# The slot table made by one-hot products on TensorE, and the first tiles in two banks

### What does this kernel compute?

```python
xn = _layernorm(x)                      # x: (4, 1024, 256)
y = mamba(xn, fwd) + flip(mamba(flip(xn), bwd))      # state scan over 1024 steps, E=512, N=16
# the ffn: a second norm, a router, two experts of eight for each token
top_v, top_i = jax.lax.top_k(logits, K)
slot = jnp.where(pos < C, experts * C + pos, E * C)
buf = jnp.zeros((E * C + 1, D)).at[slot].set(xf[tokens])
h = silu(g) * u ; yb = h @ w3           # per expert, C = 1280 slots
out.at[tokens].add(yb[slot] * weights)
return x + y + out
```

### Which lines change?

The table is built in PSUM. A slot's number is split into a row (slot divided by 80) and a column. For each of 16 turns of four token tiles, DVE makes a one-hot matrix of the row (128x512) and of the column (128x320), the latter multiplied by the token number on DVE and by the weight on GpSimd; TensorE adds the products of both, 64 matmuls, in one bank (ps_a0). DVE then puts blanks where nothing was added, and one DMA writes the table. The first unit's tiles alternate between ps_x and ps_a1 and between two buffers for u2, and softplus has a buffer of its own. The order of the prologue on every engine and of the DMA queue is new; the copy of x to the output is issued earlier.

```diff
+        in_row = [tiles_of(view(bm[i // 2], TG * P), TG) for i in range(4)]
+        to_add = [tiles_of(view(hm, TG * 2 * SR), TG) for _ in range(2)]
+        hit = [tiles_of(view(t, TG * SR), TG) for t in tg]
+        ps_tab = ps_a[0]
+
+        def first_x(ps):
+
+            return (ps_x, ps_a[1])[ps % 2]
+
+        def first_u(ps):
+
+            return (u2[:, :, :], ygT[:, :].rearrange("p (e t) -> p e t", e=ET))[ps % 2]
+
+        sp0 = sz[:, :].rearrange("p (e t) -> p e t", e=ET)
...
-            store_blank()
+            store_turned(1)
             load_x(6)
+            load_x(7)
+            store_turned(2)
+            store_rows(0)
+            store_zero(out)
             store_zero(xf_d)
             load_expert(0)
-            load_x(7)
-            store_zero(out)
-            store_turned(1)
-            store_turned(2)
-            store_rows(0)
+            store_rows(1)
             load_expert(1)
+            load_base(0)
+            store_turned(3)
+            store_b(0, 0, 0)
+            store_rows(2)
             load_expert(2)
-            store_turned(3)
+            store_turned(4)
+            store_rows(3)
             load_expert(3)
-            store_b(0, 0, 0)
-            store_rows(1)
-            store_rows(2)
-            store_turned(4)
             store_turned(5)
-            store_turned(6)
-            store_rows(3)
-            store_b(0, 1, 1)
             load_w(1)
             load_expert(4)
             load_expert(5)
             store_rows(4)
+            load_base(1)
+            store_taps(1, taps1)
+            store_b(0, 1, 1)
+            store_turned(6)
+            first_pro()
+            store_taps(0, taps)
+            store_b(0, 2, 2)
+            store_turned(7)
+            store_rows(5)
             load_expert(6)
-            store_rows(5)
+            store_table()
+            store_rows(6)
             load_expert(7)
-            store_b(0, 2, 2)
-            store_rows(6)
+            store_rows(7)
             store_b(0, 3, 3)
-            store_taps(0, taps)
-            store_taps(1, taps1)
+            first_rows()
             first_bbc()
...
-            def scatter(part):
-
-                eng.wait_ge(s_blank, 16)
-                eng.wait_ge(s_slot, part + 1)
-                eng.wait_ge(s_entry, part + 1)
-                for t in range(part * TILES // SCATTERS, (part + 1) * TILES // SCATTERS):
-                    for k in range(2):
-                        eng.indirect_dma_start(table_d, bass.IndirectOffsetOnAxis(ap=slot_sc[:, k, t:t + 1], axis=0),
-                                               entry[:, k, t, :], None, bounds_check=SLOTS - 1, oob_is_err=False)\
-                           .then_inc(s_scat[part], 16)
+            def weights(half, k):
+
+                for j in range(HT // TG):
+                    n, t0 = (half * 2 + k) * (HT // TG) + j, half * HT + j * TG
+                    eng.wait_ge(s_hit, n + 1)
+                    if n >= 2:
+                        eng.wait_ge(s_added, n - 1)
+                    eng.tensor_tensor(to_add[n % 2][:, :, SR:2 * SR], hit[n % 2],
+                                      wt[:, k, t0:t0 + TG].rearrange("p (t a) -> p t a", a=1).broadcast_to([P, TG, SR]),
+                                      ALU.mult).then_inc(s_weight, 1)
 
             make_taps(0, taps)
-            scatter(0)
-            scatter(1)
+            weights(0, 0)
+            weights(0, 1)
             make_taps(1, taps1)
+            weights(1, 0)
+            weights(1, 1)
...
             root(0, 0)
             normed(0)
@@ -951,73 +990,66 @@
             root(1, 1)
             normed(1)
             normed(2)
+            turned(1)
             root(2, 0)
-            turned(1)
-            xi_out(0, 0)
-            conv_first(0)
+            first_xi(0)
+            first_conv(0)
             normed(3)
-            tanh_conv(0)
+            turned(2)
+            first_tanh(0)
             root(3, 1)
-            turned(2)
-            proj_out(0)
             second(0)
+            second(1)
             turned(3)
+            first_proj(0)
+            first_c(0)
             root(4, 2)
-            c_out(0, 0, 0)
-            second(1)
             normed(4)
-            softplus_abs(0)
-            softplus_exp(0)
+            normed(5)
+            first_xi(1)
+            turned(4)
+            first_conv(1)
+            normed(6)
             exp_of(0)
-            normed(5)
-            softplus_log(0)
-            normed(6)
-            turned(4)
             second(2)
-            xi_out(0, 1)
-            conv_first(1)
+            second(3)
+            first_tanh(1)
+            turned(5)
+            first_softplus(0)
             normed(7)
+            turned(6)
+            turned(7)
             root(5, 2)
+            second(4)
+            first_proj(1)
+            second(5)
+            first_c(1)
+            first_xi(2)
             y_init(0, 0, 0, None)
-            turned(5)
-            tanh_conv(1)
-            turned(6)
-            proj_out(1)
-            second(3)
-            turned(7)
+            exp_of(1)
+            first_conv(2)
+            first_softplus(1)
             make_negA(0)
-            c_out(0, 1, 1)
-            exp_of(1)
-            second(4)
-            xi_out(0, 2)
-            softplus_abs(1)
-            softplus_exp(1)
-            softplus_log(1)
-            conv_first(2)
+            second(6)
+            first_tanh(2)
+            first_xi(3)
+            first_conv(3)
+            first_proj(2)
             y_init(0, 1, 1, None)
-            tanh_conv(2)
-            proj_out(2)
-            softplus_abs(2)
-            softplus_exp(2)
-            softplus_log(2)
-            second(5)
-            c_out(0, 2, 2)
-            xi_out(0, 3)
-            conv_first(3)
-            second(6)
+            first_softplus(2)
+            first_tanh(3)
+            second(7)
             y_init(0, 2, 2, None)
-            tanh_conv(3)
-            proj_out(3)
-            softplus_abs(3)
-            softplus_exp(3)
-            softplus_log(3)
-            c_out(0, 3, 3)
-            second(7)
+            first_proj(3)
+            first_softplus(3)
+            first_c(2)
+            first_c(3)
+            make_negA(1)
             y_init(0, 3, 3, None)
-            make_negA(1)
             for d in range(2):
                 eng.wait_ge(s_neg[d], 2)
             eng.wait_ge(taps_out, 32)
+            eng.wait_ge(s_table, 1)
...
+            def add_rows_of(half, k):
+
+                for j in range(HT // TG):
+                    n = (half * 2 + k) * (HT // TG) + j
+                    eng.wait_ge(s_in_row, n + 1)
+                    eng.wait_ge(s_token, n + 1)
+                    eng.wait_ge(s_weight, n + 1)
+                    for t in range(TG):
+                        ins = eng.matmul(ps_tab[:, 0:2 * SR], in_row[n % 4][:, t, :], to_add[n % 2][:, t, :],
+                                         start=(n == 0 and t == 0), stop=(n == TURNS - 1 and t == TG - 1))
+                    ins.then_inc(s_added, 1)
...
             turn_group(0)
             logits(0)
-            fold()
             turn_group(1)
             xi_first(0)
             turn_group(2)
-            conv_taps(0, 0, 0, 1, 0)
-            conv_taps(0, 0, 1, 1, 0)
-            proj(0, 0)
+            conv_taps(0, 0, 0, 1, 0, first_x(0))
+            conv_taps(0, 0, 1, 1, 0, first_x(0))
+            fold()
+            turn_group(3)
+            xi_first(1)
+            proj(0, 0, first_x(0), first_u(0))
             logits(1)
-            turn_group(3)
             logits(2)
+            c_turn(0, first_x(0))
             logits(3)
-            c_turn(0)
+            turn_group(4)
             v_in(0, 0)
-            xi_first(1)
-            turn_group(4)
             counts(0)
-            y_start(0, 0, None)
-            conv_taps(0, 1, 0, 1, 0)
+            conv_taps(0, 1, 0, 1, 0, first_x(1))
+            logits(4)
+            conv_taps(0, 1, 1, 1, 0, first_x(1))
             turn_group(5)
-            logits(4)
-            conv_taps(0, 1, 1, 1, 0)
+            add_rows_of(0, 0)
             turn_group(6)
+            add_rows_of(0, 1)
             logits(5)
-            proj(0, 1)
-            c_turn(1)
             turn_group(7)
             logits(6)
             logits(7)
+            proj(0, 1, first_x(1), first_u(1))
+            xi_first(2)
+            c_turn(1, first_x(1))
+            y_start(0, 0, None, first_u(0))
             counts(1)
             v_in(0, 1)
-            xi_first(2)
-            y_start(0, 1, None)
-            conv_taps(0, 2, 0, 1, 0)
-            conv_taps(0, 2, 1, 1, 0)
-            proj(0, 2)
-            c_turn(2)
+            conv_taps(0, 2, 0, 1, 0, first_x(2))
+            conv_taps(0, 2, 1, 1, 0, first_x(2))
+            xi_first(3)
+            add_rows_of(1, 0)
+            proj(0, 2, first_x(2), first_u(2))
```

(191 more changed lines are left out.)

47 lines of the change are left out of this document (20 added, 27 removed).

### What does the profiler show before the change?

One profiled execution on the slowest core, in us unless ns is written; L12 is line 12 of the kernel. 1 busy time (PEld: TensorE's weight loads), 2 busy tenths in 40 slices (PEclk: granted clock), 3 DMA queues, 4 the chain that ended last, 5 costly groups with the idle time before them and its releaser, 6 DMA issues.

```text
span 2375.0 us, 59103 instructions
## 1 busy us (share of the span) xinstructions
PE 2205.7 (93%) x16144; PEld 2028.5 (85%) x16144; DVE 2152.5 (91%) x2862; ACT 1641.5 (69%) x3169; POOL 2058.7 (87%) x1672
## 2 busy tenths in 40 slices
PE   6658899999999999999999999999999999999887
PEld 5558889889988998889888988988898898889776
DVE  7329999999999999999998999999999999999996
ACT  6546777777777777777776777777777777777553
POOL 0758899999999999989898998999999999999985
PEclk8659999999999999999999999999999999999999
DMA  5551212323222232223222222222223222211311
GB/s 191 104 192 60 81 46 52 90 54 79 69 65 65 48 96 52 65 72 85 70 48 71 51 79 72 65 77 60 72 54 89 52 78 72 65 42 36 90 40 20
DMA packets 117366, 170.44 MB, mean 72 GB/s; under 512 B 29171, under 2 KB 104819, under 8 KB 108853
## 3 DMA queue, kind: packets, MB, share of 16 engines
q1 hardware_dynamic: 87412, 138.01, 18.0%
q0 software_dynamic: 29696, 29.45, 9.0%
HBM read 137.56 MB, written 34.03 MB: 72 GB/s over the span
## 4 chain that ended last, share of the span: by engine, by line
PE 51%; DVE 16%; issue 15%; POOL 9%; ACT 6%; DMA 1%; DVEq 1%; ACTq 1%; POOLq 0%; SPq 0%
PE ps_m L1303 12%; PE ps_hT L1389 11%; DVE hy L1718 9%; PE ps_m L1316 9%; PE ps_x L1196 6%; POOL bm L718 6%; DVE hy L1731 4%; PE ps_q L1273 4%; PE ps_x L1206 2%; PE ps_q L1232 2%; DVE tg L1645 1%; POOL out L693 1%; PE ps_q L1265 1%; ACT ps_a L1030 1%; ACT th L864 1%
## 5 line engine op out<-in xcount | busy, mean ns | idle before, releaser
L1731 DVE SCALAR_TENSOR_TENSOR hy<-ps_hT,c_t,hy 128x512 f32<-128x512 f32 x1024 | 744.4, 727 | 48.4 <-PE ps_hT L1389 47.2
L718 POOL TENSOR_TENSOR bm<-duT,big 128x1024 f32<-128x1024 f32 x256 | 666.6, 2605 | 8.6 <-DVE hy L1718 5.2
L718 POOL TENSOR_TENSOR bm<-big 128x1024 f32<-128x1024 f32 x256 | 663.9, 2594 | 6.8 <-DVE hy L1718 3.4
L1389 PE MATMUL ps_hT<-cst,hy 128*128 128x128 f32 x4096 | 630.3, 277 | 38.9 <-DVE hy L1718 35.3
L1303 PE MATMUL ps_m<-xbT,wmoe 128*128 128x160 f32 x4096 | 624.9, 301 | 10.3 <-ACT gs L913 6.1
L1718 DVE TENSOR_TENSOR_SCAN hy<-ps_a,state,bm 128x512 f32<-128x512 f32 x480 | 611.3, 1274 | 4.5 <-ACT ps_a L1030 2.5
L1718 DVE TENSOR_TENSOR_SCAN hy<-ps_a,bm 128x512 f32<-128x512 f32 x480 | 581.8, 1213 | 28.2 <-POOL bm L718 18.2
L1303 PEld LDWEIGHTS ps_m<-xbT,wmoe 128*128 128x128 f32 x4096 | 573.6, 191 | 17.5 <-issue 13.0
L1389 PEld LDWEIGHTS ps_hT<-cst,hy 128*128 128x128 f32 x4096 | 479.8, 142 | 115.2 <-issue 78.2
L1030 ACT ACTIVATE ps_a<-big,negA 128x512 f32<-128x512 f32 x480 | 327.6, 691 | 94.8 <-DVE hy L1718 92.5
L1030 ACT ACTIVATE ps_a<-dT,negA 128x512 f32<-128x512 f32 x480 | 327.1, 691 | 63.3 <-DVE hy L1718 57.1
(11 more groups left out here) (158 smaller groups left out, 2962.2 us busy)
## 6 DMA issues: line engine op xcount, KB each, us to landing
big<-bT_d SPq DMA_DIRECT2D x64, 1024.0 KB, 5.0
wmoe<-in_w12T SPq DMA_DIRECT2D x64, 256.0 KB, 3.5
wmoe<-in_w3T SPq DMA_DIRECT2D x64, 128.0 KB, 3.4
xnP<-xnT_d SPq DMA_DIRECT2D x64, 128.0 KB, 4.5
xnE<-xnT_d SPq DMA_DIRECT2D x60, 128.0 KB, 2.1
out<-ygT POOLq DMA_DIRECT2D x60, 128.0 KB, 3.2
taps<-taps_d SPq DMA_DIRECT2D x8, 768.0 KB, 4.4
big<-in_x SPq DMA_DIRECT2D x8, 512.0 KB, 5.5
```

The source lines that it names most:

```text
L718: eng.tensor_tensor(bm[j % 2][:], duT[it.uu % 2][:, 2 * half:2 * half + 2, :], bbc[:, bass.ds(it.q % 2, 1), n, :].broadcast_to([P, 2, H]), ...
L1389: ins = eng.transpose(ps_hT[tt % 2][:, e * P:(e + 1) * P], h[n % 2][:, e, tt * P:(tt + 1) * P], ident)
L1731: eng.scalar_tensor_tensor(out=y[par][:, tt, :], in0=ps_hT[tt % 2][:, :], scalar=c_t[par][:, tt, bass.ds(it.q * NPI + n, 1)], in1=y[par][: ...
```

### How fast was the old version?

| | |
|---|---|
| median of 3 runs | 2373.8 us (2372.17 to 2380.85) |
| profiled execution | 2376.66 us, its span 2375.0 us |
| PE busy over the span | 2205.7 us (93%) |
| DVE busy | 2152.5 us (91%) |
| GpSimd (POOL) busy | 2058.7 us (87%) |
| ACT busy | 1641.5 us (69%) |
| mean granted TensorE clock, share of full | 0.973 |

### What happened to the run time?

The edit saved 1.0% of the run time.

The changed kernel took 2352.3 us (median of 4 runs, 2345.65 to 2357.45) against 2376.16 us (median of 4) of the kernel before: the ratio is 0.9898, with a 95% interval of 0.9876 to 0.992, so about 24 us less. The profiled execution took 2345.65 us, its span is 2343.9 us and the mean granted clock 0.988 (before 0.973).

What follows compares the result with a forecast made beforehand. Two chains ending together, GpSimd's 64 scatters and four tiles through one bank, were taken to set the first scan. Gains of 12, 8 and 4 less 6 for added work gave 18 us, so 2356 us, range 2338 to 2371.

Steps and rivals of the forecast that it cites:

- overlap of the tiles: First four tiles ahead of the loop: two banks let them overlap under the previous tile's softplus, 12 us gained.
- no longer waiting for GpSimd: Prologue: GpSimd's 64 scatters hold up the tap build behind them until 139.9 us; no longer waiting for it gains 8 us.
- earlier hand-over: From table request to first scan, 13.9 us: base copy goes out earlier, table load and hand-over shorten by about 4 us.
- the added work: Table comparisons, products and matmuls on DVE, GpSimd and PE in the prologue: 6 us lost on PE and DVE.
- the two chains: Ahead of the first scan: GpSimd's 64 scatters, until 139.9 us, and four first tiles through a single bank end together.
- The second bank: First tiles: input product and convolution run under the previous tile's softplus, 3 to 5 us for each of three tiles.
- The rival: Prologue: the table becomes the last chain, all 25 us of DVE before the loop, about 2386 us; slower 0.07.

### Why the prediction came out right, and where its sum was off

The forecast was 2356 us (2338 to 2371), faster with a chance of 0.68; measured were 2352.3 us. Its sum was 12 us from overlap of the tiles, 8 from no longer waiting for GpSimd and 4 from an earlier hand-over, less 6 for the added work: 18 us, where 24 were measured. The direction and the two chains were right, and that the total came so near is in part luck. With the table's work left out the change gained 41.5 us (2335.48 against 2376.98 us) where the forecast had 24, and the work cost 16 to 17 us where it had 6; the two errors nearly cancelled.

**The main cause.** The loop could not start before two things were done: four tiles through a chain of dependent steps, and 64 scatters of a table, one after the other on GpSimd. The change shortened the first and removed the second, and the loop's first scan came at 136.26 us instead of 161.84. With the new order, the two banks and the new DMA queue but the scatters kept, the kernel took 2363.85 us, 13 us below its neighbour before, and DVE stood idle for 26.80 us ahead of the first scan, at 151.60 us. With sums in their place it took 2352.3 us. By the ratios, 0.995 and 0.9898, that is 12 us from order, banks and queue together, and 12 us from the table.

**"Two chains end together" was right only within a few us, and the few us mattered.** The forecast took GpSimd's scatters, which ended at 139.9 us, as holding up the start, and counted 8 us for their removal in that state. In the timeline of the kernel before the tap store behind them goes out at 143.14 us, but the last store of rows, which the request for table rows stands behind, only at 147.34 us, when ACT is through with the fourth tile's steps:

```profile
143.14 0.34 SPq L400 DMA_DIRECT2D taps_d<-hy  x1
...
145.18 2.07 ACT L798 ACTIVATE hy<-big,wmoe 128x256 f32<-128x256 f32 x4
...
147.34 0.38 SPq L434 DMA_DIRECT2D xf_d<-hy  x1
...
148.31 0.60 ACT L871 ACTIVATE hy<-ps_q 128x512 f32<-128x512 f32 x1 [1.06 <-PE ps_q L1232]
```

Cut to a quarter in the old order, the scatters freed nothing that can be told (2374.6 against 2375.78 us, ratio 0.9991, 0.9978 to 1.0004), because the tiles were nearly as late as before: the last copy of y came at 147.45 us, 0.9 us earlier. The scatters were the wall right behind: once the tiles were faster, the 64 of them could not be done before 142 us. So the 8 us fit neither state: the scatters' removal is worth about 1 us in the old order and 12 in the new one.

**The term for the added work was mis-sized: 6 us forecast, 16 us measured.** With comparisons, products and matmuls left out and a table of blanks stored, the same kernel took 2335.48 us with its first scan at 120.13 us. The forecast did say that half of DVE's work postpones the second half's choice of experts, but of its 6 us it gave 5 to PE and so about 1 to that, since DVE was nearly empty in 100 to 125 us (3.6 us busy). DVE works in a fixed order, and there an idle stretch later on is no help. The second half's choice ended at 98.0 us with the table's work and at 89.7 us without it, and the third tile's tanh at 102.0 against 92.9 us. Then DVE multiplies with this tanh only at 107.55 us, when the next comparisons are through, and at 92.94 us, at once, where there are none. These 9.1 and 5.5 us are nearly all of the 15.5 us by which the tiles' last copy differs. In the timeline of the changed kernel:

```profile
97.87 0.17 DVE L1653 TENSOR_TENSOR wmoe<-wmoe 128x16 f32<-128x16 f32 x1
...
101.46 0.58 ACT L854 ACTIVATE th<-ps_x 128x512 f32<-128x512 f32 x1
...
105.73 1.04 DVE L1678 TENSOR_TENSOR hm<-tg,wmoe 128x320 f32<-128x320 f32 x1
106.69 0.86 DVE L1575 TENSOR_SCALAR diag<-cst,dp 128x128 f32<-128x128 f32 x4
107.48 0.16 DVE L1742 COPY xi<-xi 128x12 f32<-128x12 f32 x1
107.55 0.68 DVE L1695 SCALAR_TENSOR_TENSOR u<-th,ps_x 128x512 f32<-128x512 f32 x1
```

Also the work itself was larger: 34.8 us on DVE instead of 25. The prices came from operations that ran alone, and here DVE and GpSimd multiply the same tile side by side (next section but one). On PE it was smaller: 21.0 us busy against 27.

**The second bank was right in kind and a little less in size.** Three to five us for each of three tiles were forecast, 12 in the sum; with one bank again the kernel took 2361.79 us (ratio 0.9932 against 0.9898, 8 us) and the scan came 8.75 us later.

**The new order of the engines' work had no term in the sum.** With the table's work left out the tiles' last copy of y came at 115.44 us, 32.9 us before the 148.31 us of the kernel before, and the second bank is worth about 9 of these. The other 24 us or so (an estimate, the difference of the two) belong to the order on each engine, the further buffers, the queue, the scatters' absence and a higher clock together (0.85 in 75 to 100 us, 0.56 before). No run takes them apart. The missing scatters have a share too: with the scatters kept in this order the copy came at 126.27 us, and ACT had waited 7.65 us for a store of rows. This is the largest part of what the forecast had too small.

**The hand-over: the direction was right, its road only in part.** Four us were forecast because an earlier copy of x would shorten the table load. In the kernel before, with only that copy, the first taps' store and the next unit's first tile moved forward in the DMA queue, the time fell by 7.2 us (2368.6 against 2375.78 us), but the load of the table's rows still took 7.4 us to land, against 8.2. What became shorter was the gather of the experts' rows behind it, 2.6 us against 10.4. In the changed kernel the load lands after 3.3 us and is asked for at 124.50 us, 6.5 us before the tiles end, so the gap from the last copy of y to the first scan fell from 13.5 us (148.31 to 161.84) to 5.3 us.

**Not seen: the clock.** The granted clock in 100 to 125 us went from 0.64 to 1.00, and without the table's work it is 0.69: the sums keep TensorE at work. With matmuls that nobody reads filling TensorE's idle time before the change, the clock of 125 to 150 us rose from 0.57 to 0.93 and the last two tiles took 48.1 instead of 55.7 us, but the kernel took 2379.88 us against 2376.98 us: in its trace the scatters ended last. And without the table's work the kernel was faster by 16 us at the lower clock. So the clock that the sums bring is no more than a rebate on their cost, of a size that no run measures, and the higher clock alone gains nothing in the old order. The Trainium skill, page "TensorE: Matmul & The Clock Gate", section "What's actually happening", calls the lower clock the default from which activity releases the array; both runs agree with that (0.57 to 0.93 with matmuls added, 1.00 to 0.69 with matmuls left out).

**The rival** for the other side, a table that becomes the last chain with 2386 us (a figure for which the forecast gives no sum), did not come: the table's store was issued at 120.85 us, 10 us before the tiles' last copy.

What is open: how the 12 us of order, banks and queue divide. The bank's 8 us were measured with the sums in place, the queue's 7 us in the old order, and they need not add. With the scatters kept, the trace divides the 10.2 us by which the first scan came earlier otherwise: the request for rows went out 4.4 us earlier (143.45 against 147.90), held up by the scatters instead of the tiles, and the way from it to the scan took 8.2 instead of 13.9 us. What the sums would do in the old order alone was not run either.

### What carries over to other kernels?

When two chains hold the same start, time what each leaves if the other is made free, and do it in the new order: here removing most of one wall alone gave nothing that could be told, and as part of the whole its removal gave 12 us. Work put on an idle engine is priced by what stands behind it in that engine's fixed order, not by its share of idle time; the sums, 35 us of them on DVE, cost 16 us although that engine had been busy for only 3.6 us of 100 to 125 us. A request that the critical step needs is best put in the DMA queue ahead of the megabytes that it doesn't need: the same load of 1.2 KB landed after 7.4 and 8.2 us behind them and after 3.3 us ahead of them, which was read from the traces and not run alone.

### What did the runs show of the hardware that was not expected?

DVE and GpSimd made each other wait on products of two SBUF operands. In the timeline of the changed kernel, of the same form 128x320 and the same operands, whoever starts first takes its short time and the other one ends later:

```profile
62.38 0.49 DVE L1678 TENSOR_TENSOR hm<-tg,wmoe 128x320 f32<-128x320 f32 x1
62.47 0.98 POOL L683 TENSOR_TENSOR hm<-tg,wmoe 128x320 f32<-128x320 f32 x1 [1.15 <-PE ps_a L1198]
62.79 1.21 DVE L1669 TENSOR_TENSOR bm<-wmoe 128x512 f32<-128x512 f32 x1
...
66.63 0.72 POOL L683 TENSOR_TENSOR hm<-tg,wmoe 128x320 f32<-128x320 f32 x1 [1.43 <-DVE tg L1673]
66.65 1.04 DVE L1678 TENSOR_TENSOR hm<-tg,wmoe 128x320 f32<-128x320 f32 x1
...
67.62 0.68 DVE L1669 TENSOR_TENSOR bm<-wmoe 128x512 f32<-128x512 f32 x1
```

At 62.38 DVE is first and takes 0.49 us, GpSimd 0.98, and DVE's next comparison 1.21 instead of 0.68. At 66.63 GpSimd is 0.02 us ahead and takes 0.72, and DVE 1.04. A turn comes every 2.15 us (66.65 after 64.50). The page "SBUF — State Buffer" of the Trainium skill, section "Who interferes with whom", says that a DVE instruction with two SBUF inputs contends with a GpSimd instruction that reads SBUF, that the shared port pair is an exclusive lock, and that the order of issue decides who blocks. The trace agrees: DVE's product took 0.49 us when it started first and 1.04 us when GpSimd's had started 0.02 us before. By an estimate from these lines, splitting the two products over both engines brought nothing in such a turn: 0.49 + 0.49 on DVE alone would be 0.98 us, against 1.04 us of DVE as it is. No run here tried that.

The 64 f32 matmuls of 128x160 took 21.0 us of TensorE, most of them at a granted clock of 0.99 or 1.00 (64 to 75 and 99 to 120 us); only 16 of the 64 scatters take as long on GpSimd (16 x 1.27 = 20.3 us).
